# Causal attention in split fp32: the transposes of row blocks 0 to 3 leave TensorE, go through VectorE and DRAM, with new engine orders

### What is the reference?

```python
xn = _layernorm(x)
qkv = xn @ w_qkv.T                                    # 32 q heads, 8 k heads, 8 v heads
scores = einsum('bskgd,btkd->bkgst', qh, kh) / sqrt(128)
probs = softmax(where(causal, scores, min), axis=-1)
attn = einsum('bkgst,btkd->bskgd', probs, vh)
out = x + (attn.reshape(1, 1024, 4096) @ w_dense.T) * silu(ffn(xn))
```

### What was edited?

The "turn" items go. Row blocks 0 to 3 now take a layout and a path like the later ones: one VectorE transposition of the whole row block in its 32 x 32 squares (`flip`), four DMAs that write it to a DRAM tensor `turned` (`dw`), one DMA that reads it back transposed (`dr`). Their scores are as wide as the causal mask needs, tile by tile, in place of the widest tile's width. All 36 pairs are "land" items; of the lo halves, those of five pairs are made by VectorE, the other 31 by GpSimd. The landing buffer has 12 slots in place of 13, and the first row block of a group is carried at the end of the pass before. The item lists of all engines are new.

```diff
-LAND = 13
-TURNED = 4
-TURN_SLOTS = (12, 0)
+LAND = 12
+BY_DRAM = 4
-LAND_AT = [None] * TURNED + [1, 6, 0, 4]
+LAND_AT = [0, 1, 3, 6, 1, 6, 0, 4]
-LAND_AFTER = {4: 0, 5: 0, 6: tri(5) + 1, 7: tri(6) + 3}
+LAND_AFTER = {0: tri(7), 2: 30 - PAIRS, 3: 34 - PAIRS, 4: tri(3), 5: tri(4), 6: tri(5) + 1, 7: tri(6) + 3}
+LO_DVE = ((7, 1), (7, 4), (7, 7), (6, 1), (6, 4))
 def width(i, r):
-    return ((i + 1) * TILES if i < TURNED else i * TILES + r + 1) * Q
+    return (i * TILES + r + 1) * Q
...
+                    elif what == "dw":
+                        i, = item
+                        tiles = prob_rows(i).rearrange("p (t c) -> p t c", c=P)
+                        turned = turned_d[i % BLOCKS, 0:i % BLOCKS + 1, :, :, :, :]
+                        sp.wait_ge(flipped, r.flip_no(i))
+                        for h in range(HEADS):
+                            sp.dma_start(turned[:, :, :, h, :].rearrange("j b k c -> k (j b) c"),
+                                         tiles[h * Q:(h + 1) * Q, :, :])\
+                              .then_inc(written[i % 2], 16)
+                    elif what == "dr":
+                        i, = item
+                        row = i % BLOCKS
+                        turned = turned_d[row, 0:row + 1, :, :, :, :]
+                        slots = slice(LAND_AT[row], LAND_AT[row] + row + 1)
+                        sp.wait_ge(written[i % 2], WRITTEN0 + r.written(i))
+                        if kind != "prologue" and row in LAND_AFTER:
+                            sp.sem_inc(written_seen)
+                            sp.wait_ge(block_weighed, WEIGHED0 + PAIRS * g + LAND_AFTER[row])
+                        sp.dma_start(pt_lo[:, slots, :].bitcast(F32),
+                                     turned.rearrange("j b k h c -> (b k) j (h c)"))\
+                          .then_inc(landed[i % 2], 16)
...
                     if what == "flip":
-                        i, b = item
-                        if b == 0:
+                        i, *part = item
+                        if not part or part[0] == 0:
                             dve.wait_ge(normed_act, NORMS_ACT * r.row_no(i))
                             dve.wait_ge(normed_pool, (TILES - NORMS_ACT) * r.row_no(i))
-                        quadrant = prob_quadrants(i)[:, :, b, :]
-                        dve.transpose(quadrant, quadrant).then_inc(flipped, 1)
+                        rows = prob_quadrants(i)[:, :, part[0], :] if part else prob_rows(i)
+                        dve.transpose(rows, rows).then_inc(flipped, 1)
...
-                    if name == "ln":
+                    if name == "land":
+                        _, i, j = item
+                        slot = LAND_AT[i % BLOCKS] + j
+                        dve.wait_ge(land_hi, r.pair(i, j))
+                        dve.tensor_tensor(pt_lo[:, slot, :], pt_lo[:, slot, :].bitcast(F32),
+                                          pt_hi[:, pair_no(i % BLOCKS, j) % HI_RING, :], ALU.subtract)\
+                            .then_inc(land_lo_dve, 1)
...
-                    elif name == "turn":
-                        _, i, j = item
-                        pe.wait_ge(shared_read, r.shared_no(item) - 2)
...
-                        for tile in range(TILES):
-                            mm = pe.transpose(
-                                bank.rearrange("p (h t) -> p h t", t=P)[:, :, tile * Q:(tile + 1) * Q],
-                                prob_tile(i, tile)[:, j * P:(j + 1) * P], ident[:, :])
-                        mm.then_inc(shared_done, 1)
```

The list of the transfer queue's engine in the body, before and after:

```diff
     "sp": """
-        load.wd0 load.wd1 load.wd2 load.wd3 load.q0 load.q1 load.q2 load.q3 load.v load.k move.4.0
-        move.4.1 move.4.2 move.4.3 move.5.0 move.5.1 move.5.2 move.5.3 move.6.0 move.6.1 move.6.2
-        move.6.3 move.7.0 move.7.1 move.7.2 move.7.3
+        load.wd0 load.wd1 load.wd2 load.wd3 load.q0 load.q1 load.q2 load.q3 dw.1 load.v load.k
+        dw.2 dr.1 dr.2 dw.3 dr.3 move.4.0 move.4.1 move.4.2 move.4.3 move.5.0 move.5.1 move.5.2
+        move.5.3 move.6.0 move.6.1 move.6.2 move.6.3 move.7.0 move.7.1 move.7.2 move.7.3 dw.8 dr.8
```

More of the change, by code:

```diff
@@ L28 @@
 SCALE = float(P) ** -0.5
-CONSTS = 17
+CONSTS = 16
 WARM_UP = 36
@@ L58, with lo_on_dve @@
 SCORES = TILES * BLOCKS
-LAND_AT = [None] * TURNED + [1, 6, 0, 4]
+LAND_AT = [0, 1, 3, 6, 1, 6, 0, 4]
 COLUMNS = [list(range(i + 1)) for i in range(BLOCKS)]
 COLUMNS[6].reverse()
-LAND_AFTER = {4: 0, 5: 0, 6: tri(5) + 1, 7: tri(6) + 3}
-LANDINGS = PAIRS - tri(TURNED)
-TURN_AFTER = [tri(7) - PAIRS] * 2 + [t - 1 for t in range(2, tri(TURNED))]
+LAND_AFTER = {0: tri(7), 2: 30 - PAIRS, 3: 34 - PAIRS, 4: tri(3), 5: tri(4), 6: tri(5) + 1, 7: tri(6) + 3}
+LO_DVE = ((7, 1), (7, 4), (7, 7), (6, 1), (6, 4))
+def lo_on_dve(i, j):
+    return (i % BLOCKS, j) in LO_DVE
 def pair_no(i, j):
     return tri(i) + COLUMNS[i].index(j)
+ROW_PAIRS = [(i, j) for i in range(BLOCKS) for j in COLUMNS[i]]
 def width(i, r):
-    return ((i + 1) * TILES if i < TURNED else i * TILES + r + 1) * Q
+    return (i * TILES + r + 1) * Q
 def score_banks(i, r):
@@ L110, in whole @@
     return item[:-1] if item[0] in ("unit", "dense", "hidden") else item
[L113 to L120, removed]
 def has_hi(item):
-    return item[0] in ("vblocks", "hidden", "turn") or (item[0] == "unit" and item[1] != "v")
+    return item[0] in ("vblocks", "hidden") or (item[0] == "unit" and item[1] != "v")
 def parse(tokens):
@@ L148, in prologue @@
     pe = ln(0, 1, 2, 3) + unit("q0") + unit("q1") + ln(4, 5) + unit("q2") + ln(6, 7) \
-        + unit("q3") + unit("k") + unit("v") + [("scores", first, r) for r in tiles] + values + turns
+        + unit("q3") + unit("k") + unit("v") + [("scores", first, r) for r in tiles] + values
     units = [("unit", p, 0) for p in ("q0", "q1", "q2", "q3", "k", "v")]
@@ L157, in prologue @@
         act += [("exp", first, r)]
-    act += hi(*values) + [("norm", first, r) for r in tiles if r < NORMS_ACT] + hi(*turns)
+    act += hi(*values) + [("norm", first, r) for r in tiles if r < NORMS_ACT] + hi(("land", first, 0))
     stats, scaled = ([(name, b) for b in range(BLOCKS)] for name in ("stats", "scale"))
@@ L164, in prologue @@
         dve += [(name, first, r) for r in tiles]
-    dve += lo(*values, *turns)
+    dve += lo(*values) + [("flip", first)]
     pool = lo(*split) + [("zero_y",), ("zero_odd",)] \
-        + [("norm", first, r) for r in tiles if r >= NORMS_ACT]
-    sp = [("load", p) for p in PIECES] + [("scales",)]
+        + [("norm", first, r) for r in tiles if r >= NORMS_ACT] + lo(("land", first, 0))
+    sp = [("load", p) for p in PIECES] + [("scales",), ("dw", first), ("dr", first)]
     return {"pe": pe, "act": act, "dve": dve, "pool": pool, "sp": sp}
@@ L180 @@
[L180 to L185, removed]
@@ new lines @@
+        unit.q3.1.2 unit.q3.1.3 unit.v.1.0 unit.v.1.1 unit.v.1.2 unit.v.1.3 scores.4.0 weigh.0.0
+        weigh.1.0 scores.4.1 weigh.1.1 dense.0.0 dense.0.1 scores.4.2 scores.4.3 weigh.2.0
+        dense.0.2 dense.0.3 scores.5.0 scores.5.1 weigh.2.1 weigh.2.2 unit.q2.0.0 unit.q2.0.1
+        unit.q2.0.2 scores.5.2 scores.5.3 unit.q2.0.3 dense.1.0 dense.1.1 dense.1.2 scores.6.0
+        dense.1.3 vblocks.1 weigh.3.0 weigh.3.1 weigh.3.2 weigh.3.3 scores.6.1 dense.2.0 dense.2.1
+        dense.2.2 weigh.4.0 scores.6.2 weigh.4.1 scores.6.3 dense.2.3 weigh.4.2 unit.q0.0.0
@@ new lines @@
+        scores.7.0 scores.7.1 weigh.4.3 unit.q0.0.1 weigh.4.4 unit.q0.0.2 weigh.5.0 scores.7.2
+        unit.q0.0.3 unit.q1.0.0 unit.q1.0.1 weigh.5.1 scores.7.3 weigh.5.2 unit.q1.0.2 unit.q1.0.3
+        dense.3.0 dense.3.1 dense.3.2 dense.3.3 weigh.5.3 weigh.5.4 unit.k.0.0 unit.k.0.1
+        unit.k.0.2 weigh.5.5 weigh.6.6 unit.k.0.3 weigh.6.5 weigh.6.4 weigh.6.3 unit.q3.0.0
+        unit.q3.0.1 weigh.6.2 unit.q3.0.2 unit.q3.0.3 dense.4.0 weigh.6.1 dense.4.1 dense.4.2
+        scores.8.0 scores.8.1 dense.4.3 scores.8.2 unit.v.0.0 unit.v.0.1 scores.8.3 unit.v.0.2
@@ new lines @@
+        hi.land.4.0 exp.6.0 hi.land.4.1 exp.6.1 hi.land.4.2 hi.land.4.3 hi.land.4.4 norm.6.0
+        exp.6.2 exp.6.3 norm.6.1 hi.land.5.0 exp.7.0 hi.land.5.1 exp.7.1 hi.land.5.2 hi.land.5.3
+        hi.land.5.4 hi.unit.q0.0 hi.weigh.4 exp.7.2 hi.land.5.5 norm.7.0 exp.7.3 hi.unit.q1.0
+        norm.7.1 hi.land.6.6 hi.land.6.5 hi.land.6.4 hi.land.6.3 hi.weigh.5 hi.land.6.2
+        hi.unit.k.0 hi.land.6.1 hi.land.6.0 hi.unit.q3.0 exp.8.0 exp.8.1 exp.8.2 norm.8.0 norm.8.1
+        exp.8.3 hi.land.7.0 hi.land.7.1 hi.land.7.2 hi.land.7.3 hi.weigh.6 hi.land.7.4 hi.land.7.5
@@ new lines @@
+        inverse.2.3 flip.1 lo.unit.q0.1 max.3.1 flip.2 max.3.2 lo.unit.q1.1 max.3.3 inverse.3.0
+        inverse.3.1 lo.unit.k.1 inverse.3.2 inverse.3.3 lo.unit.q3.1 flip.3 max.4.0 lo.weigh.0
+        max.4.1 lo.unit.v.1 inverse.4.0 inverse.4.1 max.4.2 max.4.3 lo.weigh.1 inverse.4.2
+        lo.dense.0 inverse.4.3 max.5.0 max.5.1 flip.4.0 flip.4.1 flip.4.2 lo.weigh.2 max.5.2
```

(153 more changed lines are left out.)

217 lines of the change are left out of this document (57 added, 160 removed).

### What does the profiler show before the change?

One profiled execution on the slowest core, in us unless ns is written; L12 is line 12 of the kernel. 1 busy time (PEld: TensorE's weight loads), 2 busy tenths in 40 slices (PEclk: granted clock), 3 DMA queues, 4 the chain that ended last, 5 costly groups with the idle time before them and its releaser, 6 DMA issues.

```text
span 972.4 us, 15931 instructions
## 1 busy us (share of the span) xinstructions
PE 947.9 (97%) x4592; PEld 793.0 (82%) x4592; DVE 593.0 (61%) x1299; ACT 595.2 (61%) x1205; POOL 547.3 (56%) x461
## 2 busy tenths in 40 slices
PE   5899999999999999999999999999999999999997
PEld 5788878887888878888788878888788878888775
DVE  7557744677357753687357753577437763578653
ACT  3476845866466754867457754768457664656643
POOL 6143855457533855447643774438554585325878
PEclk9799999999999999999999999999999999999999
DMA  6012562043511452134511453125510535004354
GB/s 205 1 55 55 123 146 57 11 111 84 140 54 40 102 130 85 31 83 111 140 43 28 102 118 98 54 55 125 154 43 11 115 84 135 23 1 95 69 128 164
DMA packets 131704, 82.90 MB, mean 85 GB/s; under 512 B 10336, under 2 KB 118368, under 8 KB 131680
## 3 DMA queue, kind: packets, MB, share of 16 engines
q1 hardware_dynamic: 131680, 82.62, 34.2%
HBM read 25.95 MB, written 2.10 MB: 29 GB/s over the span
## 4 chain that ended last, share of the span: by engine, by line
issue 45%; POOL 31%; PE 17%; DVE 3%; SPq 2%; DMA 1%; POOLq 1%; ACT 0%; DVEq 0%
POOL pt_lo L705 14%; POOL prob_odd L699 6%; POOL w_lo L716 4%; POOL prob_even L699 4%; POOL wd_lo L716 3%; PE ps_m L1056 3%; PE ps_m L1057 3%; PE ps_m L1058 3%; SPq L633 2%; PE ps_m L1205 2%; PE ps_s L1190 1%; PE ps_o L1056 1%; PE ps_o L1058 1%; PE ps_o L1057 1%; PE ps_s L1058 1%
## 5 line engine op out<-in xcount | busy, mean ns | idle before, releaser
L705 POOL TENSOR_TENSOR pt_lo<-pt_lo,pt_hi 128x512 fp32r<-128x512 f32 x208 | 264.5, 1303 | 72.6 <-ACT pt_hi L803 71.7
L904 DVE CUSTOM_DVE_ANT_0 ps_s<-ps_s,mask 128x128 f32<-128x128 f32 (+19 forms) x256 | 188.0, 738 | 110.5 <-PE ps_s L1058 107.7
L803 ACT ACTIVATE pt_hi<-pt_lo 128x512 fp32r<-128x512 f32 x208 | 123.3, 626 | 85.5 <-DMA pt_lo<-prob_even 34.0
L1056 PE MATMUL ps_m<-xn_hi,w_hi 128*128 128x512 f32 (+1 forms) x388 | 152.5, 393 | 0.7 <-DVE xn_lo L972 0.7
L1057 PE MATMUL ps_m<-xn_lo,w_hi 128*128 128x512 f32 (+1 forms) x388 | 151.8, 391 | 0.0
L1058 PE MATMUL ps_m<-xn_hi,w_lo 128*128 128x512 f32 (+1 forms) x388 | 151.6, 391 | 0.0
L699 POOL TENSOR_TENSOR prob_even<-prob_even,small 128x128 f32<-128x128 f32 (+3 forms) x64 | 65.5, 1030 | 131.6 <-DVE small L913 131.6
L699 POOL TENSOR_TENSOR prob_odd<-prob_odd,small 128x256 f32<-128x256 f32 (+3 forms) x64 | 78.5, 1244 | 102.7 <-DVE small L913 102.7
L1056 PE MATMUL ps_s<-k_hi,q_hi 128*128 128x384 f32 (+9 forms) x384 | 130.1, 339 | 0.7 <-ACT prob_odd L761 0.7
L761 ACT ACTIVATE prob_odd<-ps_s,small 128x256 f32<-128x256 f32 (+9 forms) x128 | 98.6, 772 | 50.7 <-DVE small L904 45.0
L1057 PE MATMUL ps_s<-k_lo,q_hi 128*128 128x384 f32 (+9 forms) x384 | 128.5, 335 | 0.0
(11 more groups left out here) (108 smaller groups left out, 1758.9 us busy)
## 6 DMA issues: line engine op xcount, KB each, us to landing
pt_lo<-prob_odd SPq DMA_DIRECT2D x128, 128.0 KB, 2.4
pt_lo<-prob_even SPq DMA_DIRECT2D x128, 112.0 KB, 2.3
raw<-wqkv SPq DMA_DIRECT2D x48, 256.0 KB, 2.8
pt_lo<-prob_odd SPq DMA_DIRECT2D x128, 96.0 KB, 2.2
pt_lo<-prob_even SPq DMA_DIRECT2D x128, 80.0 KB, 2.1
raw<-wd SPq DMA_DIRECT2D x32, 256.0 KB, 3.0
prob_odd<-x SPq DMA_DIRECT2D x8, 256.0 KB, 4.9
out<-y SPq DMA_DIRECT2D x8, 256.0 KB, 2.0
```

The source lines that it names most:

```text
L705: pool.tensor_tensor(pt_lo[:, slot, :], pt_lo[:, slot, :].bitcast(F32), pt_hi[:, pair_no(i, j) % HI_RING, :], ALU.subtract)\
L803: act.activation(pt_hi[:, pair_no(i, j) % HI_RING, :], pt_lo[:, LAND_AT[i] + j, :].bitcast(F32), ACT.Copy).then_inc(land_hi, 1)
L904: dve.tensor_tensor_reduce(out=scores, in0=scores, in1=mask[:, first:first + width(i % BLOCKS, tile)], scale=-1.0, scalar=BIG, op0=ALU.add ...
L1056: pe.matmul(out, sta_hi, mov_hi, start=start, stop=False)
```

### What were the times without the change?

| | before |
|---|---|
| time, median of 3 runs | 974.62 us (971.24 to 975.35) |
| profiled execution: time, span | 974.15 us, 972.4 us |
| TensorE matmul (PE) busy | 947.9 us, 97% |
| TensorE weight load (PEld) busy | 793.0 us, 82% |
| ScalarE (ACT) busy | 595.2 us, 61% |
| VectorE (DVE) busy | 593.0 us, 61% |
| GpSimd (POOL) busy | 547.3 us, 56% |
| transfers, share of 16 DMA engines | 34.2%, 82.62 MB |
| granted TensorE clock, mean | 0.993 |

### Faster or slower?

Run time went down by 2.7%.

The changed kernel took 946.39 us (945.07 to 948.45, 4 runs) beside 973.15 us of the kernel before: a ratio of 0.9726, 95% interval 0.9695 to 0.9757, that is 26.8 us less. The time lies inside the range of the prediction and far above its point of 927 us: of a forecast gain of 46 to 48 us, some 20 us did not come. The profiled execution took 945.07 us, with a span of 943.4 us.

A forecast was written before the change was run, and what follows sets the result against it. The prediction took TensorE to bound the kernel: 974.6 - 48.7 (transposes) - 5 (narrower scores) + 6 (new waits) = 927 us, range 914 to 952.

The forecast's parts named there:

- TensorE sets the pace, and taking work from it shortens the run: Mid-run: TensorE is busy 103.5 of every 104 us, so whatever leaves it shortens the run unless a new wait replaces it.
- The price of the transposes, 48.7 us: On TensorE: removing the 320 transposes of row blocks 0 to 3 saves their groups' time, 29.0 + 19.7 = 48.7 us.
- VectorE, ScalarE and GpSimd take the added work and none comes near TensorE: Outside TensorE: GpSimd gains 52 us, to some 600 us; VectorE and ScalarE exchange work; none becomes the bound.
- 52 us were forecast: On GpSimd: 31 lo halves a group in place of 26, 5 x 8 x 1.3 us = 52 us more.
- Narrower scores, 5 us: Score matmuls of row blocks 0 to 3: 18,432 fewer columns save at most 7.9 us, taken as 5 us.
- New waits, 6 us, at the loop's seam and where rows queue: Early rows' transfers: most of their time is hidden, with some 6 us of new waits added.
- a little over 2.4: Early rows' transfers through DRAM: two trips, each probably a little over the 2.4 us of a direct one.
- The strongest way to the other side: In-order transfer queue: late early rows make TensorE wait some 8 us in each of 8 groups, ending at 985 us; slower 0.06.

### Why was the prediction right in direction and too large in size?

- **TensorE sets the pace, and taking work from it shortens the run: right.** It was busy 103.5 of every 104 us before, the pass of the loop fell from 111.65 to 106.95 us, and with 320 transposes put back alone into the changed kernel the time went from 946.39 to 967.55 us (to 970.49 us with the bursts in another place). The transposes that left TensorE are the main cause of the measured gain of 26.8 us: 21.2 us of it go when they are put back.
- **The price of the transposes, 48.7 us: the term that failed.** It was read from the busy time of their groups. There each burst of four counts from its first start to its last end, 0.60 us, but the next matmul starts 0.35 us after the first of them and only the one behind it loses another 0.09 us: 0.44 us a burst, 35 us in all. The 320 that were put back read 48.5 us in the same column and cost 21.2 us of time. The Trainium skill, Perfetto Trace Analysis, section Identifying the Most-Contended Engine, says that TensorE's matmul busy share is no good measure of how close a kernel is to roofline, because pipelined instructions look smaller in the trace; it names the matmul work done against the peak, and the busy share of the weight loads, instead. In these traces the column misled too, but the other way: the bursts looked larger than their starts, 48.7 us for 35 us. The busy time of the weight loads fell by 793.0 - 758.4 = 34.6 us, near the 35 us; no run shows that the two must agree.
- **VectorE, ScalarE and GpSimd take the added work and none comes near TensorE: right as a busy share (GpSimd 65%), and yet GpSimd's work mattered.** Its lo halves grew by 332.7 - 264.5 = 68.2 us where 52 us were forecast. TensorE's weight loads waited 16.0 us for these lo halves before and 25.9 us after; with the transposes put back they waited 12.3 us. So TensorE's freed time partly became waiting at this place. GpSimd's own pace is only part of it. Followed back one step in the trace of the kernel after, GpSimd had been working right up to the lo half in 11.6 of the 25.9 us (8.2 of 16.0 before); in 13.0 us (7.8 before) it had itself waited for ScalarE's hi half, and ScalarE for a direct transfer of a row block from 4 to 7. The same was seen the other way round: with 240 of the transposes left out of the kernel before, 26.6 us of starts were freed, two waits grew by 10.5 us, and the time fell by 16.5 us.
- **Narrower scores, 5 us: about right.** With the widths put back on TensorE alone the pass grew by 0.3 to 0.5 us, some 3 to 4 us in all (2.8 us by the times, not resolved from none). The starts of the narrow matmuls lie 0.11 us apart at 32 columns as at 128, so row blocks 0 and 1 gained next to nothing.
- **New waits, 6 us, at the loop's seam and where rows queue: right that they come, wrong in where and how much.** Inside the loop no trip through DRAM shows as a wait of TensorE, though the trips of row block 3 took 4.0 us to write and 5.5 us to read, not a little over 2.4: all the waits for lo halves stand ahead of weighings of row blocks 4 to 7, none ahead of 0 to 3. At the entry of the loop one trip has nothing in front of it: TensorE stood 9.06 us there, and ran at the 1.2 GHz level for about 6 us behind it. With that one trip left out (zeros stand in the place of its row block) the kernel took 938.31 us, 8.1 us less.

The sum, as an estimate from these rows: 35 us of starts and 4 us of narrower scores are freed; 9.9 us return as waits for GpSimd and 8.1 us at the entry; the waits of the weight loads for the old transposes' lo halves (2.9 us) and for the split of the attention (3.3 us, of which 0.9 us shows as a wait of the matmuls after) are gone. 39 - 18 + 6.2 = 27.2 us, beside 26.8 us between the medians and 29.0 us between the spans of the two profiles. The sum takes a weight load's wait as time on the path in full, which is not shown for each of them. So of the some 20 us that the forecast had too much, about 14 us are the price of the transposes (48.7 for 35), about 6 us the waits (9.9 + 8.1 - 6.2 = 11.8 for 6), and 1 us the scores.

What the new orders of the items are worth by themselves was not isolated; it is inside the terms for the waits. What is known is their worth together with the new paths and the narrower scores: with 320 transposes put back in bursts of four, a pass takes 109.87 us beside 111.65 us before, 1.8 us less, and the kernel 967.55 us beside 972.55 us, although it still has the long wait at the loop's entry.

The strongest way to the other side, early rows that come late in every group for 985 us, did not happen: in one pass of the loop TensorE's matmuls waited 0.6 us after and 0.4 us before, both for GpSimd's lo halves.

### What carries over to other kernels?

Price an instruction of TensorE that is to go by what it does to the starts of the next two instructions, not by the busy time of its group: bursts of short matmuls end late beside their neighbours, and here the column read 48.7 us for 35 us of starts. Then ask which engine TensorE waits for next: of the 35 us, some 14 turned into longer waits for another engine, so only 21 us were gained. And where work moves to a path with a long latency that the loop hides, look at the first use ahead of the loop, where nothing hides it: one trip of some 6 us, with other loads queued behind it, cost 8 us.

### What did the runs show of the hardware beyond that?

A 128 x 512 subtraction in fp32 on VectorE took 686 ns with one operand in PSUM (the old lo halves) and 1,395 ns with both operands in SBUF (the five new ones), more than GpSimd's 1,366 ns for the same work, which itself went up from 1,303 ns. The five of 36 lo halves that VectorE took over were thus, on average, no faster there than on GpSimd. The shortest of VectorE's forty took 652 ns, so two operands in SBUF do not slow the instruction by themselves; what did was not tested.

A wait of 9.06 us of TensorE was followed by a granted clock of 0.51 over the next 6 us, while after one of 2.10 us at the same place it stayed at 1.00. The length of the wait alone does not decide it: in the kernel before, a wait of 2.08 us that ended at 44.73 us was followed by a clock of 0.50 from 44.7 to 47.7 us. That an idle TensorE drops to 1.2 GHz is what the Trainium skill says too (TensorE: Matmul & The Clock Gate, section What's actually happening); the drops behind the waits of 9.06 and 2.08 us agree with it.
